# Attention kernel with an FFN beside it: head parts stored once and repeated by the loads, and the FFN jobs of a group at other steps

### Which function is being tuned?

```python
xn = (x - mean) / sqrt(var + 1e-5)
qkv = xn @ W_qkv.T + b_qkv            # per head q, k, v of 8 each
att = softmax(q @ k.T / sqrt(8)) @ v
a = att @ W_out.T + b_out
gate, y = fp4_linear(xn, w_gate), fp4_linear(xn, w_up)      # 352 wide
f = fp4_linear(silu(gate) * y, w_down)
# fp4_linear: both operands scaled by blocks of 16 to max/6 and rounded to
# 0, 0.5, 1, 1.5, 2, 3, 4, 6, then multiplied
return x + a + f
```

### What does the change do?

Each part is stored once (six stores a chunk, each part as soon as it is ready), in a DRAM layout in which a row holds both head indices and both halves. A load repeats the q part by a broadcast source where the pairings share it, so a group has twelve loads in place of four. The FFN jobs of a group become: down products of its own tiles at step 3, and the next group's two tiles turned at steps 7 and 11; the first two tiles are turned in the fill, and the last group has only the job at step 3. GpSimd rounds a tile pair right after splitting it, and the first pair's maxima come ahead in VectorE's order.

```diff
@@ -31,8 +31,10 @@
-QPART = [0, 0, 1, 1, 0, 2]
-KPART = [0, 1, 0, 1, 2, 0]
+QPART = [0, 0, 0, 1, 1, 2]
+KPART = [0, 1, 2, 0, 1, 0]
+
+RUNS = ((0, 3, 0, 0), (3, 2, 1, 0), (5, 1, 2, 0))
 NPAIR = len(QPART)
 PARTS = 3
 KROWS = NPAIR * HS
@@ -50,7 +52,7 @@
 LATE_ORDER = (1, 0, 3, 2)
 UNITS = {5: 1, 6: 1, 7: 1, 8: 2, 9: 2, 10: 1, 11: 1, 12: 1, 13: 1, 14: 1, 15: 1}
 PSLOTS = 4
-STACK_DMAS = 4
+STACK_DMAS = 12
 KEEP = 2
@@ -72,16 +74,20 @@
         eng.wait_ge(sem, value)
-def entry(s, j):
-
-    return s * HG + j + sum(t < s for t in JOB_STEPS)
+def jobs(G):
+    return JOB_STEPS if G < GROUPS - 1 else JOB_STEPS[:1]
+
+
+def entry(G, s, j):
+
+    return s * HG + j + sum(t < s for t in jobs(G))
 def build(nc, x, wqkv, bqk_in, bv_in, wout, bout, wgate, wup, wdown, out):
     x_t = x.rearrange("b (n p) c -> p (b n) c", p=P)
     out_t = out.rearrange("b (n p) c -> p (b n) c", p=P)
-    stacks_dram = nc.dram_tensor("stacks_dram", (2, 2, 2 * GROUPS, KROWS, 2 * CW), BF16).ap()
+    stacks_dram = nc.dram_tensor("stacks_dram", (2, 2 * GROUPS, PARTS * HS, 2, 2, CW), BF16).ap()
     o_dram = nc.dram_tensor("o_dram", (GROUPS, P, T), F32).ap()
     rden_dram = nc.dram_tensor("rden_dram", (GROUPS, HG, T), F32).ap()
...
@@ -326,18 +332,23 @@
             def store_parts(b, half):
                 c = b * 2 + half
-                for qk, order in enumerate((QPART, KPART)):
-                    sp.wait_ge(part3, c * 2 + qk + 1)
-                    for j, part in enumerate(order):
-                        dst = stacks_dram[qk, half, b * (2 * GB):(b + 1) * (2 * GB), HS * j:HS * (j + 1), :]
+                for part, ready in enumerate((part1, part2, part3)):
+                    for qk in range(2):
+                        sp.wait_ge(ready, c * 2 + qk + 1)
+                        dst = stacks_dram[qk, b * (2 * GB):(b + 1) * (2 * GB), HS * part:HS * (part + 1), :, half, :]
                         sp.dma_start(dst, qk_p[:, half, qk, part, :]).then_inc(parts_out[half], 16)
             def load_stacks(G, par):
                 for p in range(2):
-                    for qk, dst in enumerate((qst, kst)):
-                        sp.dma_start(dst[64 * p:64 * p + KROWS, par, :, :, :],
-                                     stacks_dram[qk, :, G * 2 + p, :, :].rearrange("h r t -> r h t")).then_inc(stacks_in, 16)
+                    for first, n, qpart, kpart in RUNS:
+                        row, rows = 64 * p + first * HS, n * HS
+                        src = stacks_dram[0, G * 2 + p, qpart * HS:(qpart + 1) * HS, :, :, :].rearrange("r i h t -> r (i h t)")
+                        if n > 1:
+                            src = src.unsqueeze(0).to_broadcast([n, HS, 4 * CW])
+                        sp.dma_start(qst[row:row + rows, par, :, :, :], src).then_inc(stacks_in, 16)
+                        src = stacks_dram[1, G * 2 + p, kpart * HS:(kpart + n) * HS, :, :, :].rearrange("r i h t -> r (i h t)")
+                        sp.dma_start(kst[row:row + rows, par, :, :, :], src).then_inc(stacks_in, 16)
             def max_rows(G, half, par):
@@ -349,7 +360,7 @@
                 sp.wait_ge(mrow_out, (u + 1) * (MROWS * 16))
                 for p in range(2):
                     src = rowmax_dram[half, :, 8 * p:8 * p + 8, :].rearrange("j n t -> j (n t)")
-                    sp.dma_start(qst[64 * p + KROWS:64 * p + SROWS, par, half, :, :], src).then_inc(qrow_in, 16)
+                    sp.dma_start(qst[64 * p + KROWS:64 * p + SROWS, par, :, half, :], src).then_inc(qrow_in, 16)
             def store_sums(G):
@@ -417,13 +428,13 @@
             for half in range(2):
                 store_parts(0, half)
             for half in range(2):
-                sp.wait_ge(parts_out[half], 2 * NPAIR * 16)
+                sp.wait_ge(parts_out[half], 2 * PARTS * 16)
             load_stacks(0, 0)
             for b in range(1, B):
                 for half in range(2):
                     store_parts(b, half)
             for half in range(2):
-                sp.wait_ge(parts_out[half], B * (2 * NPAIR * 16))
+                sp.wait_ge(parts_out[half], B * (2 * PARTS * 16))
             max_rows(0, 0, 0)
             group(0, 0, True, False)
             for G in range(1, GROUPS):
...
@@ -571,7 +582,6 @@
                     add_ffn(G - 1)
                 max_parts(G, 1)
                 if not last:
-                    round_h(G + 1)
                     restore_h(G + 1)
                 add_bias(G)
                 if G + 2 < GROUPS:
@@ -580,6 +590,7 @@
                     max_parts(G + 1, 0)
                 if G + 2 < GROUPS:
                     split_h(G + 2)
+                    round_h(G + 2)
             scale_down()
@@ -587,9 +598,9 @@
                 third_parts(pool, c)
                 if c == 1:
                     round_down()
-            for u in range(2):
-                scales_h(u)
+            scales_h(0)
             split_h(0)
+            scales_h(1)
             pool.wait_ge(vg_zero, 1)
             pool.wait_ge(v_ready, CHUNKS)
             group_values(0, 0)
@@ -597,6 +608,7 @@
             restore_h(0)
             max_parts(0, 0)
             split_h(1)
+            round_h(1)
             for G in range(GROUPS):
                 group(G, G % 2, G == GROUPS - 1)
             add_ffn(GROUPS - 1)
@@ -814,19 +826,18 @@
                     maxima(G + 1, 1, 0, 2 * (LEAD - BT))
-            maxima(0, 0, 0, 2)
-            gate(CHUNKS - 1, 0)
-            maxima(0, 0, 2, 3)
+
             h_maxima(0)
-            gate(CHUNKS - 1, 1)
-            maxima(0, 0, 3, 4)
+            maxima(0, 0, 0, 1)
+            h_inverses(0)
+            maxima(0, 0, 1, 2)
+            for k in range(CT):
+                gate(CHUNKS - 1, k)
+                maxima(0, 0, 2 + k, 3 + k)
             h_maxima(1)
-            gate(CHUNKS - 1, 2)
-            maxima(0, 0, 4, 5)
-            for u in range(2):
-                h_inverses(u)
-            gate(CHUNKS - 1, 3)
-            maxima(0, 0, 5, 16)
+            maxima(0, 0, 6, 11)
+            h_inverses(1)
+            maxima(0, 0, 11, 16)
             turn_maxima(0, 0)
             dve.wait_ge(bias_psum, 1)
...
@@ -992,13 +1003,14 @@
             def ffn_job(G, par, s):
-                e, n = entry(s, HG), JOB_STEPS.index(s)
+                e, n = entry(G, s, HG), JOB_STEPS.index(s)
                 act.wait_ge(score_psum, G * ENTRIES + (e + 1))
-                if n < 2:
-                    nc.scalar.activation(hqT[:, n, :], ring(G, e)[:, 0:3 * P], ACT.Copy).then_inc(probs_ready, 1)
-                else:
+                if n == 0:
+                    wait(act, res_ready, G - 1)
                     nc.scalar.activation(ffn[:, 2 * par:2 * par + 2, :].rearrange("p n c -> p (n c)"),
                                          ring(G, e)[:, 0:2 * P], ACT.Copy).then_inc(probs_ready, 1)
+                else:
+                    nc.scalar.activation(hqT[:, n - 1, :], ring(G, e)[:, 0:3 * P], ACT.Copy).then_inc(probs_ready, 1)
             def evacuate(G):
@@ -1015,7 +1027,7 @@
                         evacuate(G - 1)
                     if last and s == BT + 1:
                         evacuate(G)
-                    if s in JOB_STEPS:
+                    if s in jobs(G):
                         ffn_job(G, par, s)
                 if last:
@@ -1024,6 +1036,9 @@
                         cols = slice(n * 256, (n + 1) * 256)
                         nc.scalar.activation(o_e[:, 1, cols], obank[:, cols], ACT.Copy).then_inc(tail_evac, 1)
+            for n in range(2):
+                act.wait_ge(first_turned, n + 1)
+                nc.scalar.activation(hqT[:, n, :], bank[1 + n][:, 0:3 * P], ACT.Copy).then_inc(first_copied, 1)
             down_turned()
             group(0, 0, True, False)
             for G in range(1, GROUPS):
...
@@ -1151,32 +1166,36 @@
                 half, st = s // BT, s % BT
                 for j in js:
-                    e = entry(s, j)
+                    e = entry(G, s, j)
                     ring_wait(G, e)
                     p, i = order(G, s)[j] % 2, order(G, s)[j] // 2
                     nc.tensor.matmul(ring(G, e)[:, :],
-                                     kst[64 * p:64 * p + SROWS, par, st // CT, i, st % CT * P:(st % CT + 1) * P],
-                                     qst[64 * p:64 * p + SROWS, par, half, i, :],
+                                     kst[64 * p:64 * p + SROWS, par, i, st // CT, st % CT * P:(st % CT + 1) * P],
+                                     qst[64 * p:64 * p + SROWS, par, i, half, :],
                                      start=True, stop=True).then_inc(score_psum, 1)
             def ffn_job(G, par, s, tiles):
-                e, n = entry(s, HG), JOB_STEPS.index(s)
+                e, n = entry(G, s, HG), JOB_STEPS.index(s)
                 dst = ring(G, e)
-                if n == 0:
+                if n == 1:
                     pe.wait_ge(hq_ready, tiles)
                 ring_wait(G, e)
-                if n < 2:
```

(39 more changed lines are left out.)

### What did one profiled run look like?

How to read it: one execution, slowest core, us unless ns; L and a number is a source line. 1 busy time by engine, 2 the same in 40 slices (tenths; PEclk the granted TensorE clock), 3 DMA queues, 4 the chain that set the end, 5 groups by cost and what they waited for, 6 DMA issues and landing times.

```text
span 780.6 us, 17034 instructions
## 1 busy us (share of the span) xinstructions
PE 724.5 (93%) x6755; PEld 239.9 (31%) x6757; DVE 716.4 (92%) x813; ACT 639.5 (82%) x1224; POOL 356.3 (46%) x467
## 2 busy tenths in 40 slices
PE   2787898899999999999999999999999999999997
PEld 1554541232323232323232323232323232323244
DVE  6977789999999999999999999999999999999953
ACT  2656540799999999999999999999999999999983
POOL 3142328564646464646464646464646464645100
PEclk9899999999999999999999999999999999999998
DMA  5046342203030303030303230302032303030331
GB/s 155 20 145 190 122 133 80 43 3 69 7 68 6 68 6 68 7 68 5 69 5 68 60 69 6 68 6 68 6 69 59 69 5 69 6 68 6 83 97 55
DMA packets 52815, 44.37 MB, mean 57 GB/s; under 512 B 20064, under 2 KB 41840, under 8 KB 52736
## 3 DMA queue, kind: packets, MB, share of 16 engines
q1 hardware_dynamic: 52736, 43.29, 22.7%
HBM read 20.14 MB, written 23.09 MB: 55 GB/s over the span
## 4 chain that ended last, share of the span: by engine, by line
PE 54%; DVE 37%; SPq 3%; DMA 2%; issue 2%; ACT 2%; POOL 0%; ACTq 0%; DVEq 0%
DVE mx L784 29%; PE obank L1200 23%; PE mxbank L1122 22%; PE bank L1177 3%; SPq L333 2%; PE bank L1172 2%; DMA stacks_dram<-qk_p 2%; DVE amax_h L741 2%; PE bank L1157 1%; PE mxbank L1235 1%; DVE stats L610 1%; DMA x_all<-in_x 1%; PE mxbank L1092 1%; DVE h_all L734 1%; DVE late L726 1%
## 5 line engine op out<-in xcount | busy, mean ns | idle before, releaser
L784 DVE TENSOR_REDUCE mx<-mxbank 128x1 f32<-128x1024 f32 x512 | 586.2, 1210 | 17.3 <-PE mxbank L1122 16.0
L989 ACT ACTIVATE probs<-bank 128x512 f32<-128x512 f32 x1013 | 547.3, 598 | 24.6 <-PE bank L1157 15.5
L1122 PE MATMUL mxbank<-kst,qst 48*128 48x512 bf16 x1024 | 307.8, 381 | 16.0 <-DVE mx L784 14.0
L1200 PE MATMUL obank<-probs,v_g 128*32 128x256 f32 (+1 forms) x4000 | 321.2, 396 | 0.0
L1157 PE MATMUL bank<-qst,kst 51*128 51x512 bf16 x1013 | 306.1, 381 | 0.2
L1200 PEld LDWEIGHTS obank<-probs,v_g 128*32 128x32 f32 x4000 | 80.5, 108 | 202.4 <-issue 114.6
L1122 PEld LDWEIGHTS mxbank<-kst,qst 48*128 48x128 bf16 x1024 | 56.5, 94 | 218.4 <-DVE mx L784 170.4
L557 POOL TENSOR_TENSOR mrow<-mxT,zero 128x32 bf16<-128x32 f32 x32 | 8.0, 251 | 238.0 <-DVE mxT L792 238.0
L462 POOL TENSOR_SCALAR late<-late 128x704 f32<-128x704 f32 x96 | 72.5, 778 | 2.7
L1157 PEld LDWEIGHTS bank<-qst,kst 51*128 51x128 bf16 x1013 | 57.9, 94 | 13.8 <-ACT probs L989 12.3
L280 POOL TENSOR_TENSOR qk_p<-late,qk_p 128x512 bf16<-128x512 f32 x16 | 24.9, 1572 | 69.1 <-DVE probs L264 66.2
(11 more groups left out here) (135 smaller groups left out, 519.2 us busy)
## 6 DMA issues: line engine op xcount, KB each, us to landing
stacks_dram<-qk_p SPq DMA_DIRECT2D x96, 128.0 KB
qst<-stacks_dram SPq DMA_DIRECT2D x32, 192.0 KB, 4.1
kst<-stacks_dram SPq DMA_DIRECT2D x32, 192.0 KB, 4.6
o_dram<-o_e SPq DMA_DIRECT2D x15, 256.0 KB, 3.3
o_dram<-o_e SPq DMA_DIRECT2D x15, 224.0 KB, 3.8
x_all<-in_x SPq DMA_DIRECT2D x4, 512.0 KB, 6.0
out_y<-h_all SPq DMA_DIRECT2D x7, 256.0 KB, 2.3
rowmax_dram<-mrow SPq DMA_DIRECT2D x96, 8.0 KB
```

Source lines behind the costliest of these rows:

```text
L784: nc.vector.tensor_reduce(mx[:, half, col:col + 1], mxbank[n % 2][:, :], AX_X, ALU.max).then_inc(max_read, 1)
L989: nc.scalar.activation(probs[:, slot(G, s), order(G, s)[j], :], ring(G, e)[:, :], ACT.Exp, scale=SCALE).then_inc(probs_ready, 1)
L1122: m = nc.tensor.matmul(mxbank[n % 2][:, s * 512:(s + 1) * 512], qst[64 * p:64 * p + KROWS, par, half, i, t * P:(t + 1) * P], kst[64 * p:64 ...
L1200: m = nc.tensor.matmul(obank[32 * k:32 * k + 32, cols], v_g[:, par, i:i + 2, :].rearrange("p a b -> p (a b)"), probs[:, slot(G, s), k, col ...
```

### What were the times without the change?

| | before |
|---|---|
| median of 3 runs | 785.51 us |
| profiled execution | 782.35 us, span 780.6 us |
| busy share: PE, DVE, ACT, POOL | 93%, 92%, 82%, 46% |
| L784, maxima reductions | x512, 1210 ns each |
| L989, exponentials | x1013, 598 ns each |
| DMA packets | 52815, 44.37 MB |

### What happened to the run time?

The kernel now needs 1.2% less time.

| | before | after |
|---|---|---|
| median | 785.27 us | 774.13 us |
| ratio, 95% interval | | 0.9883 [0.9862, 0.9905] |
| profiled execution | 782.35 us, span 780.6 | 774.25 us, span 772.5 |
| DMA packets | 52815, 44.37 MB | 43952, 38.09 MB |

The kernel is 1.2% faster, 1.4 us from the predicted 775.5 us.

The account below looks back on a forecast made before the run. Store waits were taken to hold up the projections, VectorE's maxima and TensorE's products to limit the groups. 785.5 - 8 (projections) - 1.3 (fill) - 1 (last group) gave about 775.5 us, range 769 to 782 us.

Parts of the forecast that it names:

- the main mechanism: Projections, about 35 to 108 us: ScalarE waits 17.0 us for stores, and VectorE in turn 7.1 us in three chunks.
- both, fewer and earlier: Projections: twelve stores a chunk halved to six, four able to leave before the third part, about 1.2 us of issue behind it.
- The gain in the projections: Projections: three VectorE waits of 7.1 us plus 2.8 us behind them make 9.9 us, of which 8 us taken as gained.
- a new wait behind the first group's loads: Projections: the first group's twelve loads queue ahead of the third chunk's stores and may make one new wait.
- the knock-on: Projections: behind each of three waits the TensorE and ScalarE chain is late, VectorE idling another 0.93 us, 2.8 us in all.
- The fill, forecast 1.3 us shorter: Fill: VectorE's 1.30 us of idle time at 142.94 goes, as the first maxima rows come earlier.
- TensorE's wait for the maxima rows: Fill: TensorE waiting for the first maxima rows was named as the source of VectorE's 1.30 us idle time at 142.94.
- The last group, forecast 1 us shorter: Last group: loses two jobs whose copies take 0.49 us each on ScalarE, about 1 us gained.
- In the other groups nothing is gained: Other groups: jobs only change places; VectorE's maxima and TensorE's products stay the limit, so no gain.
- The strongest way to a slower kernel: Groups: twelve loads too late for step 4, a 1.5 us wait in each of 15 groups, giving 798 us; held unlikely.

### Why was the prediction right?

The time was right (775.5 us forecast, 774.13 us measured) and so was the main mechanism: stores in one lump held up the projections. Its sum was less right: one gain was 4.1 us too small, one term had the wrong sign (2.6 us off), two losses of 3.3 us together were missing and one gain was 0.4 us too large. That these nearly cancelled is luck. The forecast terms add up to 10.3 us, rounded there to 10; the traced executions differ by 8.1 us, the medians by 11.1 us.

**Main cause.** In the projections the kernel before issued a chunk's twelve stores in one lump behind the third part, and ScalarE waited 17.0 us in all for a part buffer to come free; VectorE waited for ScalarE. With each part stored as soon as it was ready, VectorE finished the last chunk 12.1 us earlier (95.92 instead of 108.01 us). The order of issue is enough for it: with twelve stores and the old layout kept and only the order changed, the last chunk was finished at 95.66 us. With six stores, all behind the third part, and the twelve loads it was finished at 101.29 us; only one wait was left there, of 5.2 us, for stores issued behind the first group's loads. The prediction named both, fewer and earlier, and did not tell them apart. No run shows a gain from the rest of the change: the new order of issue and the new order in the fill, with twelve stores, four loads and the old FFN jobs, measured 0.9868 [0.9834, 0.9902] of the kernel before, the whole change 0.9883 [0.9862, 0.9905]. The order of issue alone took 769.64 us in its one execution without the long half clock, beside 783.1 us for the kernel before.

**The gain in the projections, forecast 8 us, was 12.1 us.** The 7.1 us for which VectorE waited on the part copies are gone. I had counted 2.8 us of idle time behind these waits, and then taken 1.9 us off for a new wait behind the first group's loads. That wait came (2.3 us of ScalarE, once) and cost VectorE some 0.4 us: the chunk behind it took 10.0 us, the last two 9.6 us. And the idle time behind late activations fell from 8.8 to 4.2 us, by 4.6 us; 7.1 + 4.6 = 11.7 us, about what was measured. The step that failed is the size of the knock-on: I looked at one idle stretch behind a wait and not at the following ones. TensorE, which had stood idle in each wait, then ran in part at half clock (a mean of 0.84 and 0.73 in the two stretches of 4 us at the last wait and behind it), and VectorE waited for its FFN operands a second time (idle 1.01 and 0.67 us at 102.09 and 103.62 us, where it is idle 0.38 and 0.33 us in a chunk without a wait). That the low clock made them late is not shown by a run of its own, but it fits: in the changed kernel the clock held behind its one wait for stores, and there VectorE was idle once, for 0.90 us, and then no more than 0.17 us. In the changed kernel the clock is at 1.0 from 36 us to the end of the fill.

**The fill, forecast 1.3 us shorter, was 1.3 us longer** (from the last restored chunk to the first exponential 36.16 instead of 34.84 us). The step that failed is the path to the first exponential: I took TensorE's wait for the maxima rows to be the end of it. That wait did shrink, from 1.42 to 0.30 us, and gained nothing, because ScalarE's first exponential follows on a table load of 1.28 us, which starts only behind ScalarE's last copy of the fill, 1.9 us ahead of the exponential in both kernels. TensorE now waits 1.20 us for that exponential instead. Ahead of this, VectorE now handles the first FFN tiles before most of the maxima, and waits 1.90 us there for GpSimd, which is still at the third parts of the last chunk; in the kernel before it had waited 0.42 us at this place, for TensorE. VectorE is busy almost without a break in the rest of the fill, so the difference shows in its length. It comes from the new order and not from the turned tiles: with the new order and nothing turned in the fill it took 36.18 us too, in two kernels.

**The last group, forecast 1 us shorter, was 0.6 us shorter** (39.30 instead of 39.90 us from the sums of group 14 to the last ones).

**"In the other groups nothing is gained" missed two small losses.** A period took 39.22 instead of 39.09 us, 1.6 us over 13 of them. With the jobs moved alone and four loads it was 39.22 us too, with four loads and the old jobs 39.09 to 39.10 us, so it is the jobs: VectorE idles 0.84 and 0.19 us in a group where it had idled 0.75 and 0.17 us. And group 0 took 1.7 us longer (42.32 instead of 40.66 us), as the granted clock was at 0.5 for 6.8 us at its start; sixteen products of values took 1.94 us there instead of 1.07 us. With six stores in a lump, and with the stores and the order of the fill changed but not the jobs, the clock was at 0.5 for 3.4 us at this place, and group 0 took 41.6 us in both. The sum is then -12.1 + 1.3 + 1.7 + 1.6 - 0.6 = -8.1 us, the difference of the two profiled executions.

**The strongest way to a slower kernel was real, and hidden.** I had priced twelve loads a group as possibly too late for step 4. With the stores and loads changed and the FFN jobs left at their old steps, TensorE did wait for the loads in most groups, and a period took 39.47 to 39.49 us, 5 us more over 13 groups than the 39.09 us with four loads. In the changed kernel no such wait is left. The timelines give the reason: the twelve down products (1.60 us) now stand in front of step 4 where three turning products (0.55 us) did, and its maxima products start 12.0 instead of 11.0 us behind the issue of the first load. So the job move, which alone made the kernel 0.5% slower (786.9 against 783.1 us), covers the loads: 39.22 instead of 39.47 us a group. Four loads and the old jobs, at 39.09 us, need no cover. On these loads a page has a rule that no run here tests: by the Trainium skill, page "DMA: Bandwidth & Descriptors", section "Why a DMA increments its semaphore by 16 and not by 1", a transfer is spread over the largest number of engines up to 16 that divides the slowest dimension of both sides. A broadcast source with 3 there would by that rule use three engines at most, which is an estimate.

**What stays open** is why the clock falls to 0.5 for about 41 us. With the stores reordered and everything else in the fill as before, it did so in three of four executions, with twelve stores as with six. With VectorE's new order in the fill it did so in two of ten executions (six early stores, old jobs) and none of four (twelve early stores, old jobs), and with the whole change, also with its six stores in a lump, in none of twelve. That might suggest that the new order prevents it. But with the jobs moved, the same new order and the stores as before, it came in four of ten executions, and the kernel before, with the old order, had it by its times in 12 of 34. Nor does a thin stretch of TensorE decide it. TensorE was busy 2.13 of 4 us just before the fall with the old order. The kernel before has the same stretch (2.13 of 4 us from 116 us on), and in the traced execution its clock held. The thinnest stretch of the changed kernel there, where it held, is busy 2.58 us, and so is the one that ended 5 us before the fall with the jobs moved alone. The counts are small and the cause is not shown.

### What carries over to other kernels?

When a buffer is freed by its stores, issue each store behind the producer of its own data, and look at this before reducing the number of stores: with twelve stores in the right order the projections ended as early as with six, and the layout, the loads and the groups could stay as they were. When a change trades few large transfers for many small ones, count the issue time of all of them up to the first reader, and see what stands just before that reader; here 1.1 us of other work hid waits that cost 5 us in all without it. When a wait is to be removed at the start of a stage, see what else its first instruction waits for: here a table load of 1.28 us ended as late, and 1.1 us less of waiting gained nothing. Where a stalled engine feeds TensorE, count the following stretches too: the wait was 7.1 us, its removal gave 12.1 us.

### What did the runs show of the hardware?

The granted clock in these traces is either 0.5 or 1.0 (1.2 or 2.4 GHz); values between are means over a stretch. That agrees with what the Trainium skill, page "TensorE: Matmul & The Clock Gate", section "Part 1: The HAM clock gate (the "warmup" mystery)", says of two states. Unexpected was the length of some stretches: with parts stored once and the old order in the fill, after TensorE had been busy 2.13 of 4 us, the clock stayed at 0.5 for 41 us, though TensorE was busy 4.00 of 4.00 us in nearly all of it. It made the fill 49.0 us long, where the same order of the fill took 34.8 us in the kernel before. In other places the clock came back after 3.4 or 6.8 us.

A load with a broadcast source took longer to issue. SyncE's timeline of the changed kernel (start us, us) has loads of 24, 16 and 8 rows in pairs, `qst` and then `kst`; the first two of `qst` have a broadcast source and take 0.25 to 0.31 us more than their partners, the third has none and takes 0.07 us more:

```profile
210.55 0.76 SPq L349 DMA_DIRECT2D qst<-stacks_dram  x1
211.36 0.45 SPq L351 DMA_DIRECT2D kst<-stacks_dram  x1
211.84 0.66 SPq L349 DMA_DIRECT2D qst<-stacks_dram  x1
212.54 0.41 SPq L351 DMA_DIRECT2D kst<-stacks_dram  x1
213.00 0.36 SPq L349 DMA_DIRECT2D qst<-stacks_dram  x1
213.40 0.29 SPq L351 DMA_DIRECT2D kst<-stacks_dram  x1
```
